# Long cross attentions: the odd steps' scores ahead of their ring units, key projections in even steps

## The chip, the cores and the metric

One Trainium2 chip, one core of it. The metric is the device time of one execution in microseconds. The kernel before took 7869.26 us (median of three runs, 7866.73 to 7894.56).

## The reference

A decoder of four layers over 32 sequences of 100 tokens of width 128. Each layer has a self attention, a cross attention on a context of 1444 rows and a feed-forward block. The cross attentions of layers 0, 1 and 3 are the long ones that matter here; layer 1 has a mask over the context and biases. Layer 0's in the reference:

```python
Q = _split(q @ Wq.T, N_HEADS)      # 16 heads of 8
K = _split(k @ Wq.T, N_HEADS)
V = _split(v @ Wq.T, N_HEADS)
scores = jnp.einsum('bhqd,bhkd->bhqk', Q, K) / jnp.sqrt(jnp.asarray(d_k, Q.dtype))
attn = jax.nn.softmax(scores, axis=-1)
out = jnp.einsum('bhqk,bhkd->bhqd', attn, V)
```

Layer 3's has 8 heads of 16. Per sequence that is 100 x 1444 scores for each head, their softmax, and the sum of values.

## The kernel before

The whole decoder is one program of twelve stages in a row, with activations kept on the chip. The long cross attentions are one function, `cross_attention`, called as s1x (layer 0), s4x (layer 1, masked) and s10x (layer 3). It treats the 32 sequences ("batches") one after the other.

Queries and keys are split into bf16 parts whose products are stacked along the rows of the matmul. For 16 heads that needs 48 rows a head, so two heads lie above each other in the array (rows 0 and 64, `X == 2`, 8 pairs); for the 8 heads of s10x it needs 96 rows and one head fills the array (`X == 1`). The softmax shifts by the true maximum of each row, so scores are computed twice: once in another layout for the maxima, a batch ahead, and once for the softmax.

A batch is cut into NE steps, 24 in s1x and s4x, 12 in s10x. In step g:

- *Scores* (line 758, in s4x after mask matmuls of line 750): eight matmuls into one of two buffers `sc` of two PSUM banks each. ACT takes their exponential into one of four buffers `p` (line 896). The scores of step g wait for the exponential of step g-2.
- *Ring units* share three PSUM banks, taken in turn. A unit waits until the reader of the unit three before it has read that bank. The maxima are two units a step (line 705), read by DVE (line 977, with mask line 974). Other units come in named steps of the table `AT`: the value projection of the next batch in three parts `V` (line 717, read by ACT, 838), the key projection of the batch three ahead in three parts `K` (line 712, read by ACT, 829 or 831), the transposed shift `s` (721, ACT 843), and the three units of the batch before's output, `Z` (725, DVE), `z` (728, ACT 847 or 849) and `O` (731, DVE).
- *Values* (line 776): in each odd step the sums of values of two earlier steps, 16 fp32 matmuls that stand as 32 in the trace.

The order on PE, and likewise on ACT for the things that it reads, is written out by hand: per step first all ring units of the slot, then the scores, and in odd steps the values. `slots(t)` fills the slots and the class `Ring` computes from that order which bank a unit takes and whom it waits for. The projected keys are split on ACT (`head`, line 814, and `mid`, 818, at the steps of `AT`) and POOL (914, 917), written to DRAM by SP and read back in the stacked layout; SP waits for counts of scores before it loads. The context for the next keys is loaded by SP (line 568) once the last `V` unit is done.

Of the kernel before, what the change touches and what calls it, by code (L numbers as in the profile page):

```python
# [13 lines left out]
ACT = mybir.ActivationFunctionType  # L14
# [7 lines left out]
B, S, D = 32, 100, 128  # L22
# [54 lines left out]
def after(eng, sem, n):  # L77

    if not (isinstance(n, int) and n <= 0):
        eng.wait_ge(sem, n)  # L80
# [348 lines left out]
def cross_attention(nc, name, G, I, acc, src, H, wq, bq, wk, bk, wv, bv, wo, bo, masked):  # L429
# [16 lines left out]
    X = 2 if RQ <= 61 else 1  # L446
    P = H // X
    RS = RQ + 3
    NE = H * NCH // 8
    NQ = H // 4  # L450
    PQ = 4 // X
    NP = 4
    assert X == 2 or not masked
    AHEAD = 3 if X == 2 else 1
    TURN = (P - AHEAD) * NE // P - (0 if X == 2 else 1)
    AT = {"Z": 3, "z": 5, "O": 7, "s": TURN + 5, "V": (2, 4, 6), "K": (12, 13, 14), "head": 16, "mid": 21} if X == 2 else \
         {"Z": 3, "z": 4, "O": 5, "s": TURN + 1, "V": (2, 4, 5), "K": (6, 7, 8), "head": 9, "mid": 11}
    scale = 1.0 / float(np.sqrt(d))

# [3 lines left out]
    def slots(t):  # L463

        out = [[] for _ in range(NE)]
        if t <= B - 2:
            own = max_units(1, range(AHEAD, P))
            for g in range(TURN):
                out[g] += own[len(own) * g // TURN:len(own) * (g + 1) // TURN]
            out[AT["s"]].append((("s",), "act"))  # L470
            for n, g in enumerate(AT["V"]):
                out[g].append((("V", n), "act"))
        if t <= B - 3:
            more = max_units(2, range(AHEAD))
            for g in range(TURN, NE):
                n = g - TURN
                out[g] = more[len(more) * n // (NE - TURN):len(more) * (n + 1) // (NE - TURN)] + out[g]
        if t <= B - 4:
            for n, g in enumerate(AT["K"]):
                out[g].append((("K", n), "act"))  # L480
        if t >= 1:
            out[AT["Z"]].append((("Z",), "dve"))
            out[AT["z"]].append((("z",), "act"))
            out[AT["O"]].append((("O",), "dve"))
        return out
# [9 lines left out]
    with Stage(nc, name) as st:  # L495
# [14 lines left out]
        p = [st.sb(f"p{j}", [KC, 2, 4 * S]) for j in range(NP)]  # L510
# [7 lines left out]
        z = st.sb("z", [S, D])  # L518
# [12 lines left out]
        sc = [st.ps(f"sc{j}", [128, 2, BANK]) for j in range(2)]  # L531
# [152 lines left out]
        def _(pe):  # L684
# [102 lines left out]

            def body(b, j):
                for g, slot in enumerate(slots(b)):
                    for unit, _ in slot:  # L790
                        ring_unit(b, j, unit)
                    scores(b, j, g)
                    if g == 1 and b >= 1:
                        values(b - 1, 1 - j, NE - 2)
                        values(b - 1, 1 - j, NE - 1)
                    elif g % 2 == 1 and g > 1:
                        values(b, j, g - 3)
                        values(b, j, g - 2)
# [9 lines left out]
        @block.scalar  # L808
        def _(act):
            def head(b, j):  # L810

                act.wait_ge(ring_act, plan.get(b - 3, ("K", 2), "read") if b >= 2 else plan.get(-1, (f"K{b}", 2), "read"))
                after(act, k_out, 96 * b)
                nc.scalar.activation(kpart[0][:, 0:S2], k[:, :], ACT.Copy).then_inc(k_head, 1)

            def mid(b, j):
                act.wait_ge(k_used, b + 1)
                nc.scalar.activation(kpart[1][:, 0:S2], krest[:, :], ACT.Copy).then_inc(k_mid, 1)

            def ring_unit(t, j, unit):  # L820
                bank = ring[plan.get(t, unit, "bank")]
                kind = unit[0]
                if kind in ("K", "K0", "K1"):
                    if unit[1] == 0:
                        after(act, k_used, t + 3 if kind == "K" else int(kind[1]))
                    act.wait_ge(ring_full, plan.get(t, unit, "full"))
                    at, w = SEGS[unit[1]]
                    if bk is not None:
                        m = nc.scalar.activation(k[:, at:at + w], bank[:, 0:w], ACT.Identity, bias=bias[:, 1:2])
                    else:  # L830
                        m = nc.scalar.activation(k[:, at:at + w], bank[:, 0:w], ACT.Copy)
                elif kind == "V":
                    if unit[1] == 0:
                        after(act, pv_done, t * NE)
                    act.wait_ge(ring_full, plan.get(t, unit, "full"))
                    c0 = unit[1] * 4
                    for n, c1, c2 in ((KC, 0, 3), (LAST, 3, 4)) if unit[1] == 2 else ((KC, 0, 4),):
                        m = nc.scalar.activation(v1[1 - j][0:n, c0 + c1:c0 + c2, :, 0:d].rearrange("p c h f -> p (c h) f"),
                                                 bank[0:n, c1 * D:c2 * D].rearrange("p (x f) -> p x f", f=d), ACT.Copy)
                elif kind == "s":  # L840
                    after(act, shift_in, 16 * X * (t + 1))
                    act.wait_ge(ring_full, plan.get(t, unit, "full"))
                    m = nc.scalar.activation(shiftT[:, :], bank[0:3 * H, 0:S // 2].bitcast(BF16), ACT.Copy)
                elif kind == "z":
                    act.wait_ge(ring_full, plan.get(t, unit, "full"))
                    if bv is not None:
                        m = nc.scalar.activation(zT[:, :], bank[:, 0:S], ACT.Identity, bias=bias[:, 3:4])
                    else:
                        m = nc.scalar.activation(zT[:, :], bank[:, 0:S], ACT.Copy)
                m.then_inc(ring_act, 1)  # L850

            def query_head(g):
                act.wait_ge(q_full, g + 1)
                if bq is not None:
                    nc.scalar.activation(qpart[0][:, g * GT:(g + 1) * GT], sc[g % 2][:, g // 2 % 2, 0:GT], ACT.Identity, bias=bias[:, 0:1]).then_inc(q_head, 1)
                else:
                    nc.scalar.activation(qpart[0][:, g * GT:(g + 1) * GT], sc[g % 2][:, g // 2 % 2, 0:GT], ACT.Copy).then_inc(q_head, 1)

            def query_mid(g):
                act.wait_ge(q_rest, g + 1)  # L860
                nc.scalar.activation(qpart[1][:, g * GT:(g + 1) * GT], qrest[g % 2][:, :], ACT.Copy).then_inc(q_mid, 1)

            def copy_sums(b):
                act.wait_ge(pv_done, (b + 1) * NE)
                n = H // 4 * S
                nc.scalar.activation(zraw[:, 0:n], zps[:, 0:n], ACT.Copy).then_inc(zraw_done, 1)

            act.wait_ge(weights_in, 16 * len(loads))
            query_head(0)
            for g in range(1, NG):  # L870
                query_head(g)
                query_mid(g - 1)
            query_mid(NG - 1)
            act.wait_ge(cleared, CLEARS)
            for unit, reader in START:
                if reader == "act":
                    ring_unit(-1, 1, unit)
                    if unit == ("K0", 2):
                        head(0, 0)
                    if unit == ("V", 2):  # L880
                        mid(0, 0)
                    if unit == ("K1", 2):
                        head(1, 1)
                        mid(1, 1)
                    if unit == ("K", 2):
                        head(2, 0)
                        mid(2, 0)

            def body(b, j):
                for g, slot in enumerate(slots(b)):  # L890
                    for unit, reader in slot:
                        if reader == "act":
                            ring_unit(b, j, unit)
                    act.wait_ge(sc_full, b * NE + g + 1)
                    after(act, pv_done, b * NE + g - 3)
                    nc.scalar.activation(p[g % NP][:, :, :], sc[g % 2][:, :, 0:4 * S], ACT.Exp, scale=scale).then_inc(exp_done, 1)  # L896
                    if g == 1 and b >= 1:
                        copy_sums(b - 1)
                    if g == AT["head"] and b <= B - 4:
                        head(b + 3, 1 - j)  # L900
                    if g == AT["mid"] and b <= B - 4:
                        mid(b + 3, 1 - j)

            for b in range(B):
                body(b, b % 2)
            copy_sums(B - 1)
            ring_unit(B, 0, ("z",))

# [1928 lines left out]
```

## Time and profile before

| | us |
|---|---|
| median of three runs | 7869.26 |
| profiled execution | 7881.51 |
| its span | 7879.7 |
| PE busy / DVE / ACT | 6686.8 / 4501.1 / 3936.3 |
| L974 DVE, maxima of s4x, 1536 times | 929.1 |
| L977 DVE, maxima of s1x, 1536 times | 915.0 |
| L896 ACT, exponentials of s4x, 768 times | 637.0 |

The span is the time from the first to the last instruction. Busy times are unions of intervals per engine; matmuls are pipelined and their ends are modelled, so a matmul's interval can hold time in which it waited. A row of the view in order of time has its start, its length, the engine, the line, what it writes and reads, a count, and in brackets the engine's idle time before it with what ended that.

### The profile page before, as it was taken

The numbers are of one execution on the slowest core, as the hardware profiler recorded it, in microseconds if no ns is written. First come the engines' busy times: TensorE is split into PE (matmuls) and PEld (weight loads), VectorE is DVE, ScalarE is ACT, GpSimd is POOL, SyncE is SP. The second block draws the span as 40 slices with busy tenths as digits, with TensorE's granted clock in tenths as the row PEclk, the third lists the DMA queues.
The fourth block names the chain that finished last, engine by engine and source line by source line (L and its number), as shares of the span: only waits on it lengthen the run. The fifth ranks groups of instructions, "written<-read, shape, count | busy, mean of one in ns | idle before, by whom it ended". The sixth has DMA issues, their size and how long they took to land. (4 is left out here: it accounts for less than half of the span.)

```text
span 7879.7 us, 190136 instructions
## 1 busy us (share of the span) xinstructions
PE 6686.8 (85%) x74861; PEld 4111.4 (52%) x74861; DVE 4501.1 (57%) x10642; ACT 3936.3 (50%) x9411; POOL 1381.5 (18%) x922
## 2 busy tenths in 40 slices
PE   7979999997989799999988987787669866777787
PEld 4535555664446366666654445454445534555542
DVE  5758888873456577777753335534437634555531
ACT  4745666662146466666643336542227624555531
POOL 1221111110012234334410002200002202112100
PEclk9988999998999899999989997798559977889886
DMA  0015555540000355555510000052110006666600
GB/s 23 1 58 163 159 153 152 165 130 20 0 11 1 90 156 153 146 157 158 155 43 27 0 6 0 0 183 77 45 41 2 1 30 202 177 177 183 181 27 12
DMA packets 287037, 682.90 MB, mean 87 GB/s; under 512 B 113657, under 2 KB 153078, under 8 KB 279374
## 3 DMA queue, kind: packets, MB, share of 16 engines
q1 hardware_dynamic: 286286, 672.33, 29.6%
q8 instruction: 539, 8.83, 0.5%
q14 instruction: 212, 1.74, 0.1%
HBM read 413.78 MB, written 242.88 MB: 83 GB/s over the span
## 5 line engine op out<-in xcount | busy, mean ns | idle before, releaser
L974 DVE CUSTOM_DVE_ANT_0 s4x_junk<-s4x_ps_ring,s4x_maskb 100x482 f32<-100x482 f32 (+1 forms) x1536 | 929.1, 656 | 332.3 <-PE s4x_ps_ring L705 314.8
L977 DVE TENSOR_REDUCE s1x_seg_max<-s1x_ps_ring 100x1 f32<-100x482 f32 (+1 forms) x1536 | 915.0, 651 | 236.9 <-PE s1x_ps_ring L705 212.6
L896 ACT ACTIVATE s4x_p<-s4x_ps_sc 128x800 f32<-128x800 f32 x768 | 637.0, 837 | 230.3 <-PE s4x_ps_sc L758 229.1
L977 DVE TENSOR_REDUCE s10x_seg_max<-s10x_ps_ring 100x1 f32<-100x482 f32 (+1 forms) x768 | 467.1, 653 | 475.1 <-PE s10x_ps_ring L705 465.6
L896 ACT ACTIVATE s1x_p<-s1x_ps_sc 128x800 f32<-128x800 f32 x768 | 629.7, 836 | 142.4 <-PE s1x_ps_sc L758 137.0
L705 PE MATMUL s1x_ps_ring<-s1x_kst,s1x_qmax 48*100 48x482 bf16 (+1 forms) x1536 | 444.8, 408 | 96.3 <-DVE s1x_seg_max L977 74.7
L705 PE MATMUL s4x_ps_ring<-s4x_kst,s4x_qmax 48*100 48x482 bf16 (+1 forms) x1536 | 412.7, 400 | 33.3 <-DMA s4x_kst<-k_parts 15.9
L371 DVE TENSOR_TENSOR s5f_hid<-s5f_acted,s5f_ps_wt 128x400 f32<-128x400 f32 x288 | 163.9, 571 | 329.4 <-ACT s5f_acted L348 217.9
L776 PE MATMUL s1x_ps_zps<-s1x_p,s1x_v 128*32 128x100 f32 x12288 | 348.7, 254 | 1.7 <-issue 1.6
L776 PE MATMUL s4x_ps_zps<-s4x_p,s4x_v 128*32 128x100 f32 x12288 | 344.5, 252 | 2.0 <-issue 2.0
L758 PE MATMUL s1x_ps_sc<-s1x_qst,s1x_kst 51*128 51x100 bf16 x6144 | 336.2, 207 | 1.6 <-ACT s1x_p L896 1.3
L348 ACT ACTIVATE s5f_acted<-s5f_ps_gate,s5f_b 128x400 f32<-128x400 f32 x288 | 171.1, 594 | 313.7 <-PE s5f_ps_gate L309 311.6
L896 ACT ACTIVATE s10x_p<-s10x_ps_sc 128x800 f32<-128x800 f32 x384 | 309.3, 830 | 23.3 <-PE s10x_ps_sc L758 15.0
L758 PE MATMUL s4x_ps_sc<-s4x_qst,s4x_kst 51*128 51x100 bf16 x6144 | 318.6, 204 | 0.0
L758 PEld LDWEIGHTS s4x_ps_sc<-s4x_qst,s4x_kst 51*128 51x128 bf16 x6144 | 264.0, 94 | 101.9 <-issue 0.2
L750 PE MATMUL s4x_ps_sc<-s4x_maskbT,ident_bf 64*128 64x400 bf16 x1536 | 314.9, 336 | 0.0
L750 PE MATMUL s4x_ps_sc<-s4x_maskbS,s4x_swap 64*128 64x400 bf16 x1536 | 307.9, 328 | 0.0
L758 PEld LDWEIGHTS s1x_ps_sc<-s1x_qst,s1x_kst 51*128 51x128 bf16 x6144 | 230.1, 98 | 124.1 <-issue 56.3
L705 PEld LDWEIGHTS s1x_ps_ring<-s1x_kst,s1x_qmax 48*100 48x100 bf16 x1536 | 143.2, 121 | 264.9 <-DVE s1x_seg_max L977 178.0
L776 PEld LDWEIGHTS s1x_ps_zps<-s1x_p,s1x_v 128*32 128x32 f32 x12288 | 261.9, 110 | 34.3 <-issue 2.7
L712 PE MATMUL s10x_ps_ring<-s10x_ctx,s10x_wk 128*128 128x482 f32 (+1 forms) x192 | 142.8, 843 | 161.2 <-DMA s10x_ctx<-in_ctxT 151.3
L705 PE MATMUL s10x_ps_ring<-s10x_kst,s10x_qmax 96*100 96x482 bf16 (+1 forms) x768 | 254.9, 408 | 27.4 <-DMA s10x_kst<-k_parts 25.3
(668 smaller groups left out, 14750.9 us busy)
## 6 DMA issues: line engine op xcount, KB each, us to landing
k_parts<-s1x_k SPq DMA_DIRECT2D x192, 384.0 KB, 4.9
s1x_kst<-k_parts SPq DMA_DIRECT2D x256, 288.0 KB, 4.9
k_parts<-s4x_k SPq DMA_DIRECT2D x192, 384.0 KB, 5.3
s4x_kst<-k_parts SPq DMA_DIRECT2D x256, 288.0 KB, 5.0
k_parts<-s10x_k SPq DMA_DIRECT2D x192, 384.0 KB, 4.1
s10x_kst<-k_parts SPq DMA_DIRECT2D x64, 1152.0 KB, 7.4
s7xa_ctx<-in_ctx SPq DMA_DIRECT2D x32, 768.0 KB, 4.3
s1x_ctx<-in_ctxT SPq DMA_DIRECT2D x32, 722.0 KB, 5.0
```

Source lines behind the costliest of these rows:

```text
L348: i = nc.scalar.activation(acted[u % 2][:, :], gate_ps[u % 2][:, 0:GT], ACT.Gelu_apprx_tanh, bias=b1_sb[:, u:u + 1])
L371: nc.vector.tensor_tensor(hid[j][:, :], src[:, :], wt_ps[e % 2][:, 0:GT], ALU.mult).then_inc(hid_ready, 1)
L705: m = nc.tensor.matmul(bank[0:S, 0:w], qmax[bj][rows(x, RQ), pair, :], kst[bj][rows(x, RQ), pair, at:at + w], start=True, stop=True)
L712: m = nc.tensor.matmul(bank[:, 0:w], wk_sb[:, :], ctx[bj][:, at:at + w], start=True, stop=True)
L750: nc.tensor.matmul(dst, pick[at, :], tile, start=(y == 0), stop=False, skip_group_check=True)
L758: m = nc.tensor.matmul(sc[g % 2][:, y, slot * S:(slot + 1) * S], kst[j][rows(x, RS), pair, c * KC:(c + 1) * KC], qst[j][rows(x, RS), pair, ...
L776: m = nc.tensor.matmul(zps[32 * n:32 * n + 32, quad * S:(quad + 1) * S], v1_all[j][:, at:at + 32], tile, start=(c == 0), stop=(c == NCH - 1))
L896: nc.scalar.activation(p[g % NP][:, :, :], sc[g % 2][:, :, 0:4 * S], ACT.Exp, scale=scale).then_inc(exp_done, 1)
L974: nc.vector.tensor_tensor_reduce(junk[((3 * pair + sg) * X + x) % 2][:, 0:w], bank[0:S, 0:w], maskb[bj][:, at:at + w], 1.0, -3.0e38, ALU.a ...
L977: nc.vector.tensor_reduce(top, bank[0:S, 0:w], AX.X, ALU.max).then_inc(ring_dve, 1)
```

## The change

Two edits, both in `cross_attention`. On PE and on ACT the order within an odd step is turned round: the scores first (on ACT their exponential first), then the slot's ring units, then the values as before; even steps stay. That holds for s10x too. In the two stages with 24 steps the parts of the key projection go to steps 12, 14 and 16 in place of 12, 13 and 14, and the first splitting copy from 16 to 17.

```diff
-    AT = {"Z": 3, "z": 5, "O": 7, "s": TURN + 5, "V": (2, 4, 6), "K": (12, 13, 14), "head": 16, "mid": 21} if X == 2 else \
+    AT = {"Z": 3, "z": 5, "O": 7, "s": TURN + 5, "V": (2, 4, 6), "K": (12, 14, 16), "head": 17, "mid": 21} if X == 2 else \
          {"Z": 3, "z": 4, "O": 5, "s": TURN + 1, "V": (2, 4, 5), "K": (6, 7, 8), "head": 9, "mid": 11}
...
             def body(b, j):
                 for g, slot in enumerate(slots(b)):
+                    if g % 2 == 1:
+                        scores(b, j, g)
                     for unit, _ in slot:
                         ring_unit(b, j, unit)
-                    scores(b, j, g)
+                    if g % 2 == 0:
+                        scores(b, j, g)
                     if g == 1 and b >= 1:
...
+            def exponentials(b, g):
+                act.wait_ge(sc_full, b * NE + g + 1)
+                after(act, pv_done, b * NE + g - 3)
+                nc.scalar.activation(p[g % NP][:, :, :], sc[g % 2][:, :, 0:4 * S], ACT.Exp, scale=scale).then_inc(exp_done, 1)
...
                 for g, slot in enumerate(slots(b)):
+                    if g % 2 == 1:
+                        exponentials(b, g)
                     for unit, reader in slot:
                         if reader == "act":
                             ring_unit(b, j, unit)
-                    act.wait_ge(sc_full, b * NE + g + 1)
-                    after(act, pv_done, b * NE + g - 3)
-                    nc.scalar.activation(p[g % NP][:, :, :], sc[g % 2][:, :, 0:4 * S], ACT.Exp, scale=scale).then_inc(exp_done, 1)
+                    if g % 2 == 0:
+                        exponentials(b, g)
                     if g == 1 and b >= 1:
```

## Rows read from the trace of the kernel before

**Rows 1.** Busy times by stretch (s1x, s4x, s10x): PE, PEld, DVE, ACT, POOL, clock, DMA.
```profile
629.40:1804.00 1174.60, 1080.09 (x21056) 702.90 (x21059) 927.93 (x1750) 810.24 (x1130) 170.16 (x58) 0.99 0.54 148
2766.30:4065.00 1298.70, 1280.92 (x24140) 844.45 (x24139) 949.10 (x3221) 845.66 (x1130) 480.55 (x148) 1.00 0.54 145
6547.40:7538.00 990.60, 775.01 (x11033) 525.37 (x11036) 503.14 (x1020) 501.28 (x746) 169.67 (x58) 0.89 0.61 177
```

**Rows 2.** Waits in s1x: who waited for whom, us in total, times, longest.
```profile
DVE s1x_seg_max L977 <- PE s1x_ps_ring L705: 190.0, 282, 2.2
...
PE s1x_ps_ring L705 <- DVE s1x_seg_max L977: 73.4, 240, 0.7
...
PEld s1x_ps_sc L758 <- ACT s1x_p L896: 23.9, 40, 0.7
```

**Rows 3.** PE in order of time, s4x, steps 10 and 11 of one batch.
```profile
3405.64 0.41 PE L705 MATMUL s4x_ps_ring<-s4x_kst,s4x_qmax 48*100 48x482 bf16 x2
3405.89 0.33 PE L750 MATMUL s4x_ps_sc<-s4x_maskbT,ident_bf 64*128 64x400 bf16 x2
...
3406.41 0.80 PE L705 MATMUL s4x_ps_ring<-s4x_kst,s4x_qmax 48*100 48x480 bf16 x2
3406.81 0.34 PE L750 MATMUL s4x_ps_sc<-s4x_maskbT,ident_bf 64*128 64x400 bf16 x1
...
3407.66 0.89 PE L776 MATMUL s4x_ps_zps<-s4x_p,s4x_v 128*32 128x100 f32 x32
3408.49 0.41 PE L705 MATMUL s4x_ps_ring<-s4x_kst,s4x_qmax 48*100 48x482 bf16 x2
```

**Rows 4.** DVE in order of time, s4x, the same two steps.
```profile
3406.09 0.66 DVE L974 CUSTOM_DVE_ANT_0 s4x_junk<-s4x_ps_ring,s4x_maskb 100x482 f32<-100x482 f32 x1 [0.44 <-PE s4x_ps_ring L705]
...
3406.67 0.66 DVE L974 CUSTOM_DVE_ANT_0 s4x_junk<-s4x_ps_ring,s4x_maskb 100x482 f32<-100x482 f32 x1
```

**Rows 5.** PE in order of time, s1x, steps 8 and 9.
```profile
1200.94 0.41 PE L705 MATMUL s1x_ps_ring<-s1x_kst,s1x_qmax 48*100 48x480 bf16 x2
...
1201.37 0.36 PE L705 MATMUL s1x_ps_ring<-s1x_kst,s1x_qmax 48*100 48x482 bf16 x1
...
1203.43 0.41 PE L705 MATMUL s1x_ps_ring<-s1x_kst,s1x_qmax 48*100 48x482 bf16 x2
```

**Rows 6.** DVE in order of time, s1x, step 7.
```profile
1199.22 1.23 DVE L977 TENSOR_REDUCE s1x_seg_max<-s1x_ps_ring 100x1 f32<-100x482 f32 x2 [0.47 <-PE s1x_ps_ring L705]
```

**Rows 7.** PE in order of time, s1x: pair, V, Z, z, O, K.
```profile
1189.61 0.41 PE L705 MATMUL s1x_ps_ring<-s1x_kst,s1x_qmax 48*100 48x480 bf16 x2
1189.97 1.16 PE L717 MATMUL s1x_ps_ring<-s1x_wv,s1x_ctx 128*128 128x128 f32 x8
...
1191.88 0.64 PE L725 MATMUL s1x_ps_ring<-ident,s1x_zraw 128*100 128x128 f32 x4 [0.15 <-ACT s1x_v L838]
...
1195.74 0.31 PE L728 MATMUL s1x_ps_ring<-ident,s1x_z 100*128 100x100 f32 x1
...
1199.43 0.47 PE L731 MATMUL s1x_ps_ring<-s1x_zT,s1x_wo 128*128 128x100 f32 x2 [0.22 <-ACT s1x_v L838]
...
1210.53 1.07 PE L712 MATMUL s1x_ps_ring<-s1x_ctx,s1x_wk 128*128 128x480 f32 x2
```

**Rows 8.** Line 843 (one shift copy a batch), s4x: ns min/median/max, first and last start.
```profile
L843 ACT ACTIVATE s4x_shiftT<-s4x_ps_ring x32: 231/248/248, 2756.2 to 4034.8; 48x100 bf16<-48x100 bf16 x32
```

**Rows 9.** PE in order of time, s1x, step 0 of two batches in a row.
```profile
1187.11 0.41 PE L705 MATMUL s1x_ps_ring<-s1x_kst,s1x_qmax 48*100 48x482 bf16 x2
...
1224.27 0.41 PE L705 MATMUL s1x_ps_ring<-s1x_kst,s1x_qmax 48*100 48x482 bf16 x2
```

**Rows 10.** Groups by line, s1x from 700 to 1700 us: count, busy, mean ns, idle before.
```profile
L914 POOL TENSOR_TENSOR s1x_krest<-s1x_k 128x1444 f32<-128x1444 f32 x26 | 76.2, 2932 | 722.2 <-ACT s1x_k L814 722.2
```

**Rows 11.** PE in order of time, s10x, the first key projection of a batch.
```profile
7048.36 1.94 PE L712 MATMUL s10x_ps_ring<-s10x_ctx,s10x_wk 128*128 128x482 f32 x2 [3.84 <-DMA s10x_ctx<-in_ctxT]
```

**Rows 12.** ACT in order of time, s1x, two exponentials in a row.
```profile
1212.11 1.56 ACT L896 ACTIVATE s1x_p<-s1x_ps_sc 128x800 f32<-128x800 f32 x2
```

## The prediction

> **What bounds the kernel now.** I read the long stages first, since the edit touches only the three cross attentions. Busy times by stretch [rows 1] show their lengths, 1174.6 us (s1x), 1298.7 us (s4x) and 990.6 us (s10x). In s4x PE looks full (1280.9 us busy), in s1x nearly so (1080.1), DVE stands at 928 and 949, ACT below both, and the granted clock is 1.00 or 0.99 (2.4 GHz) in the two long ones. In s10x it is 0.89 and no engine is full.
>
> Then the waits of s1x [rows 2]: DVE waits 190.0 us for maxima from PE in 282 pieces, and PE waits 73.4 us for DVE to hand a ring bank back, in 240. Both wait for each other within one stage: neither is the bound throughout, so what matters is how the order of PE's program spaces the maxima.
>
> Then PE and DVE in order of time, in two steps without other units. In s4x [rows 3] the pair of maxima of the even step goes out at 3405.64 and the scores at 3405.89, 0.25 later: the two matmuls of a pair run side by side. The scores take 0.52 (to 3406.41). The odd step's pair follows at once, but the second of it, the fourth unit of the two steps, starts only at 3406.81: three banks, and the first unit's bank comes back 0.72 us after DVE began on it at 3406.09 [rows 4]. Then 0.85 for that unit and the scores, 0.83 for the values (3407.66 to 3408.49): 2.85 us for two steps. DVE needs 4 x 0.58 (3406.09 to 3406.67) = 2.32. The gap in front of the odd pair holds only scores, 0.52; that in front of the even pair holds scores and values, about 1.5. DVE therefore starves once and holds PE once in each two steps. In s1x [rows 5] the same two steps take 2.49 (1200.94 to 1203.43), pair and scores 0.43 together; DVE needs 4 x 0.57 = 2.28 (two maxima in 1.23 us, the second 0.66) [rows 6].
>
> **The change, part by part.** No matmul, copy or transfer is added or removed; the units of the ring keep their order but for two key projections. What moves is the place of 12 of 24 scores in a sequence (6 of 12 in s10x). PE's period of two steps becomes: odd pair, values, even pair, scores, scores. Now 0.83 of values stands in front of the even pair and two scores in front of the odd one.
>
> *Plain period in s4x.* A pair followed by an fp32 group takes 0.36 (1189.61 to 1189.97) [rows 7]; I use 0.34 to 0.36. PE: 0.34 + 0.83 + 0.25 + 0.52 + 0.52 = 2.46. DVE starts 0.45 after the pair's issue [rows 3, 4], its bank is back 0.72 later, at 1.17: just when the third unit wants to go. DVE's 2.32 is shorter, so PE sets 2.46: 0.39 less than 2.85.
>
> *Plain period in s1x.* PE 0.34 + 0.83 + 0.24 + 0.19 + 0.19 = 1.79, DVE 2.28. DVE becomes the bound, as long as the third unit comes in time. That loop is: bank back (0.71 after DVE's start on the third unit), second unit of the next pair to third unit 1.17, issue to DVE 0.44: 2.32. I take 2.31: 0.18 less than 2.49.
>
> *Even steps with a V or K unit* (a fp32 projection of the context, ring units too). V is busy 1.16 and K 1.07, the next group starting about 0.07 before the end, as for the values (0.89 busy, 0.83 to the next): 1.09 and 1.00 [rows 7, 3]. The unit is the third after the odd pair's second, whose bank is back at 0.45 + 0.58 + 0.72 = 1.75 of the period; PE is there at 0.34 + 0.83 + 0.34 = 1.51. A new wait of 0.24, with two steps' scores, and behind those their exponentials, queued after it. K period in s4x 1.75 + 1.00 + 1.04 = 3.79, V 3.88; in s1x 1.72 + 1.00 + 0.38 = 3.10, and up to 0.5 more where DVE enters with work in hand (the first K, and the third, after the shift arithmetic).
>
> *Steps 3, 5, 7* carry Z (0.57), z (0.24), O (0.40) [rows 7] behind the odd pair. The z copy on ACT now stands behind that step's exponential; V2 needs its bank. In s1x that ends 2.04 us into the period, where PE would arrive at 2.02: nothing.
>
> Unit by unit with these numbers a batch becomes, in s4x: 3.88 (V0) + 4.43 (Z, V1) + 4.30 (z, V2) + 3.02 (O) + 3 x 3.79 (K) + 2.93 (s, with its own wait) + 4 x 2.46 = 39.8 against 41.25 now (31 shift copies apart, 2756.2 to 4034.8) [rows 8]: 1.5 less. All of it comes from the five periods without V, K, Z, z or O; the seven others give 0.5 back. In s1x: 3.71 + 3.71 + 3.62 + 2.27 + (3.62 + 3.10 + 3.55) + 2.77 + (2.29 + 1.77 + 2.42 + 2.31) = 35.1 against 37.16 (1187.11 to 1224.27) [rows 9]: 2.0 less. The 1.77 is a period in which PE, not DVE, is last, after a K.
>
> 29 of 32 batches have all steps: s1x -59, s4x -43.
>
> *The keys' move* (12, 13, 14 to 12, 14, 16; the first splitting copy on ACT from 16 to 17). It lengthens nothing by itself: the second copy stays at step 21, two periods (about 4.7 us) behind the first, and POOL's subtraction between the two takes 2.93 us [rows 10], with POOL free before it. Were POOL late, ACT would wait in step 21 with the last exponentials behind. SP's key transfers follow that second copy and the counts of scores, which come no later.
>
> *s10x* gets the order too, with its keys unmoved. There PE stands idle for the context in front of K0, 3.84 us in this batch [rows 11], and that transfer goes out only when V2 (step 5) has ended. The scores of step 5 filled this idle time; now they stand in front of V2. Price: at most 0.38 a batch (twice the 0.19 of s1x, since all eight matmuls use the same rows; an estimate), at least 0 where SP comes to that transfer late anyway. I take half: +6 us.
>
> Sum: -59 - 43 + 6 = -96. The profiled execution took 7881.5 us, so 7785 like for like; it is 12 us above the median of 7869.3 of the runs shown, against which I predict **7773 us**.
>
> A busy share speaks against s4x: 1280.9 of 1298.7 us of PE leaves 17.8 us [rows 1]. But the row at 3406.41 counts two matmuls as 0.80 us busy where a pair elsewhere is 0.41 [rows 3]: the wait for the bank is inside "busy". The Trainium skill, "Perfetto Trace Analysis", section "Identifying the Most-Contended Engine", says that matmul occupancy is no good measure of how near TensorE is to its limit; the row agrees. By the busy share the sum would be -59 - 18 + 6 = -71 instead of -96.
>
> **The rivals.**
> *PE is full in s4x* (the busy share is right): 7798 us. For it: 17.8 us idle. Against it: the 0.80 us row.
>
> *The gain is given back at V and K.* Four maxima now meet three banks in a row around the values, and nine units a batch (V, K, Z, z, O) stand among them. If each waits 0.2 us longer than I have it, a mean of 1.8 a batch over both stages (104 us) is gone: 7877 us. For it: PE's 240 waits for DVE in s1x [rows 2], and the 0.24 that I already book. Against it: each of these waits follows from DVE's start times, which the rows give.
>
> *The waits at V and K do not come.* Without 0.21 to 0.24 at seven units a batch, 29 x 7 x 0.45 = 91 us more: 7682 us. For it: DVE may enter these periods with less in hand. Against it: DVE has 2.28 of work in a period of 2.31.
>
> *The odd scores wait for ACT* (slower). There are two score buffers; an odd step's scores need the exponential of the step two before it, and now follow the even ones by 0.2 to 0.5 us instead of a whole step. If ACT, with V and K copies, the head and mid copies ahead of its exponentials, is one exponential late at a place, PE stands 0.72 us there (two in 1.56 us, one 0.84) [rows 12], with maxima and values queued behind, and DVE starves. Three places a batch cost more than 1.8; at four: 29 x 2 x 4 x 0.72 = 167, so 7940 us. Against it: PE waits 23.9 us in all for exponentials in s1x, 0.7 a batch [rows 2], and ACT is busy 810 of 1174.6 us [rows 1].
>
> **Chances.** Forecast 0.55 (7735 to 7810 by itself: 0.4 us a batch either way in both stages, and 0 to 11 in s10x), PE full 0.12, given back 0.13, waits that don't come 0.11, ACT late 0.09. The first, second and fourth are faster by over 0.5% (39 us, about what a measurement can tell from no change): 0.78. Same 0.13, slower 0.09. The range 7680 to 7860 takes in the rival below and most of the way to no change; it leaves out the slower case, most of "given back" and a little of the lowest.
>
> **What would show it.** In order of time two scores groups stand back to back; two plain steps take 2.46 in s4x (third and fourth units together again) and about 2.3 in s1x with DVE without gaps. DVE's wait for PE falls in s4x, PE's wait for DVE in s1x moves to V and K. A batch is 39.8 and 35.1 us, one of s10x longer by some 0.2. Wrong it would be if the odd scores show a wait for exponentials, or if plain steps shorten and K or V periods grow by as much.

## The result, and the profile after

The changed kernel takes 7756.43 us (median of 4 runs, 7750.74 to 7764.04) against 7871.1 us of the kernel before beside it: ratio 0.9849, 95% interval 0.9828 to 0.987. That is 115 us less; 7773 was predicted, in a range of 7680 to 7860. The profiled execution took 7764.04 us, its span is 7762.2 us. In the rows below the lines of the kernel after are shifted: the maxima's reads are L983 (s4x) and L986 (s1x), the exponentials L869, the head's copy L817. PEld is PE's loading of weights.

Busy times by stretch, s1x, s4x and s10x (PE, PEld, DVE, ACT, POOL, clock, DMA), as in [rows 1]:

```profile
627.80:1740.00 1112.20, 1048.15 (x21064) 661.98 (x21067) 922.69 (x1750) 779.94 (x1130) 170.36 (x58) 0.99 0.58 157
2704.50:3949.00 1244.50, 1210.20 (x24139) 789.12 (x24135) 950.59 (x3221) 810.04 (x1131) 480.59 (x148) 1.00 0.56 151
6436.90:7420.00 983.10, 766.97 (x11044) 516.93 (x11043) 504.76 (x1020) 492.86 (x746) 169.77 (x58) 0.89 0.61 178
```

The stretches are 62.4, 54.2 and 7.5 us shorter at the same clock, 124.1 together; the span is 117.5 shorter, so the rest of the program is 6.6 us longer in this pair of profiles. VectorE's busy time has hardly moved. PE's has fallen by 32 and 71 us in s1x and s4x though no matmul is gone: "busy" held waits for a bank, as in the row of 0.80 of [rows 3]. That row is two records of 0.36 and 0.40 us that start 0.39 apart, where the two of an unhindered pair start together: the record of the first covers the wait of the second.

Waits in s1x and s4x (who waited for whom: us in total, times, longest):

```profile
DVE s1x_seg_max L986 <- PE s1x_ps_ring L705: 154.9, 281, 2.2
PEld s1x_ps_ring L712 <- DVE s1x_seg_max L986: 36.8, 84, 1.4
PE s1x_ps_ring L705 <- DVE s1x_seg_max L986: 19.3, 100, 0.9
PEld s1x_ps_sc L758 <- ACT s1x_p L869: 18.6, 73, 0.5
...
DVE s4x_junk L983 <- PE s4x_ps_ring L705: 237.9, 218, 3.5
...
PEld s4x_ps_ring L712 <- DVE s4x_seg_max L983: 38.0, 83, 0.6
PEld s4x_ps_sc L750 <- ACT s4x_p L869: 0.2, 1, 0.2
```

In s4x before, VectorE's wait was

```profile
DVE s4x_junk L974 <- PE s4x_ps_ring L705: 309.3, 459, 1.8
```

VectorE waits 71 us less for maxima in s4x, and 35 us less in s1x than in [rows 2]. In s1x PE waits for VectorE at a pair 19.3 us instead of 73.4, and new waits stand where they were booked, at the key projections (L712: 36.8 us, 5.9 before). Scores wait for exponentials less than before (18.6 against 23.9).

PE in order of time, s4x, two plain steps (steps without other units), where [rows 3] had 2.85 us, and the two with K0:

```profile
3200.78 0.41 PE L705 MATMUL s4x_ps_ring<-s4x_kst,s4x_qmax 48*100 48x482 bf16 x2
3201.03 0.33 PE L750 MATMUL s4x_ps_sc<-s4x_maskbT,ident_bf 64*128 64x400 bf16 x2
...
3201.55 0.33 PE L750 MATMUL s4x_ps_sc<-s4x_maskbT,ident_bf 64*128 64x400 bf16 x2
...
3202.08 0.37 PE L705 MATMUL s4x_ps_ring<-s4x_kst,s4x_qmax 48*100 48x480 bf16 x2
3202.37 0.89 PE L776 MATMUL s4x_ps_zps<-s4x_p,s4x_v 128*32 128x100 f32 x32
3203.20 0.41 PE L705 MATMUL s4x_ps_ring<-s4x_kst,s4x_qmax 48*100 48x482 bf16 x2
3203.78 1.08 PE L712 MATMUL s4x_ps_ring<-s4x_ctx,s4x_wk 128*128 128x482 f32 x2 [0.17 <-DVE s4x_seg_max L983]
3204.79 0.34 PE L750 MATMUL s4x_ps_sc<-s4x_maskbT,ident_bf 64*128 64x400 bf16 x2
...
3205.84 0.37 PE L705 MATMUL s4x_ps_ring<-s4x_kst,s4x_qmax 48*100 48x482 bf16 x2
```

The plain period is 3200.78 to 3203.20, 2.42 us. The odd step's pair is one row of 0.37, where "busy" was 0.80 before. The key projection starts 0.58 after its pair. A pair ahead of an fp32 group was booked at 0.34, which leaves a wait of 0.24; the row's bracket shows 0.17 of idle time, from the end of the pair's record on, ended by VectorE. That period, odd pair to odd pair (3202.08 to 3205.84), is 3.76.

The same in s1x, one plain period, 1066.59 less 1064.28 = 2.31 us:

```profile
1064.28 0.36 PE L705 MATMUL s1x_ps_ring<-s1x_kst,s1x_qmax 48*100 48x482 bf16 x1
1064.83 0.40 PE L705 MATMUL s1x_ps_ring<-s1x_kst,s1x_qmax 48*100 48x482 bf16 x1 [0.18 <-DVE s1x_seg_max L986]
1065.16 0.89 PE L776 MATMUL s1x_ps_zps<-s1x_p,s1x_v 128*32 128x100 f32 x32
1065.98 0.41 PE L705 MATMUL s1x_ps_ring<-s1x_kst,s1x_qmax 48*100 48x482 bf16 x2
1066.22 0.53 PE L758 MATMUL s1x_ps_sc<-s1x_qst,s1x_kst 51*128 51x100 bf16 x16
1066.59 0.36 PE L705 MATMUL s1x_ps_ring<-s1x_kst,s1x_qmax 48*100 48x480 bf16 x1
```

The odd pair is still split, its second matmul 0.55 us behind the first: here VectorE, not PE, sets the period. One batch of each stage, first exponential to first exponential of the next, in ACT's rows:

```profile
1087.11 0.84 ACT L869 ACTIVATE s1x_p<-s1x_ps_sc 128x800 f32<-128x800 f32 x1 [0.22 <-PE s1x_ps_sc L758]
1122.14 0.84 ACT L869 ACTIVATE s1x_p<-s1x_ps_sc 128x800 f32<-128x800 f32 x1 [0.23 <-PE s1x_ps_sc L758]
3183.80 0.84 ACT L869 ACTIVATE s4x_p<-s4x_ps_sc 128x800 f32<-128x800 f32 x1 [0.51 <-PE s4x_ps_sc L758]
3223.22 0.84 ACT L869 ACTIVATE s4x_p<-s4x_ps_sc 128x800 f32<-128x800 f32 x1 [0.52 <-PE s4x_ps_sc L758]
```

35.03 us in s1x (37.15 before) and 39.42 in s4x (41.26); these are also the medians over the stages, and "a batch" below is always that median. A stretch of steps is timed in the same way, from the exponential of its first step to that of the step behind its last.

### The profile page after: what moved, and what is told of

The parts are those of the page before. It is cut to its first block and busy times, and to the rows that moved or that the text cites. A ratio compares the mean times of both kernels' runs of the same rounds, so it can differ in the third digit from the quotient of the medians.

```text
span 7762.2 us, 190136 instructions
## 1 busy us (share of the span) xinstructions
PE 6575.5 (85%) x74861; PEld 4006.6 (52%) x74861; DVE 4500.9 (58%) x10642; ACT 3862.1 (50%) x9411; POOL 1382.5 (18%) x922
## 5 line engine op out<-in xcount | busy, mean ns | idle before, releaser
L983 DVE CUSTOM_DVE_ANT_0 s4x_junk<-s4x_ps_ring,s4x_maskb 100x482 f32<-100x482 f32 (+1 forms) x1536 | 929.9, 656 | 277.0 <-PE s4x_ps_ring L705 243.0
L986 DVE TENSOR_REDUCE s1x_seg_max<-s1x_ps_ring 100x1 f32<-100x482 f32 (+1 forms) x1536 | 909.7, 652 | 179.8 <-PE s1x_ps_ring L705 177.7
L986 DVE TENSOR_REDUCE s10x_seg_max<-s10x_ps_ring 100x1 f32<-100x482 f32 (+1 forms) x768 | 468.5, 653 | 466.8 <-PE s10x_ps_ring L705 449.9
L869 ACT ACTIVATE s4x_p<-s4x_ps_sc 128x800 f32<-128x800 f32 x768 | 601.6, 836 | 122.8 <-PE s4x_ps_sc L758 121.7
L869 ACT ACTIVATE s1x_p<-s1x_ps_sc 128x800 f32<-128x800 f32 x768 | 599.0, 836 | 66.0 <-PE s1x_ps_sc L758 65.4
L705 PE MATMUL s4x_ps_ring<-s4x_kst,s4x_qmax 48*100 48x482 bf16 (+1 forms) x1536 | 342.6, 394 | 19.1 <-DMA s4x_kst<-k_parts 16.2
L869 ACT ACTIVATE s10x_p<-s10x_ps_sc 128x800 f32<-128x800 f32 x384 | 298.6, 831 | 10.1 <-PE s10x_ps_sc L758 9.9
L776 PEld LDWEIGHTS s4x_ps_zps<-s4x_p,s4x_v 128*32 128x32 f32 x12288 | 259.3, 110 | 76.1 <-issue 68.0
L758 PEld LDWEIGHTS s4x_ps_sc<-s4x_qst,s4x_kst 51*128 51x128 bf16 x6144 | 231.9, 94 | 110.1 <-issue 1.1
L758 PE MATMUL s4x_ps_sc<-s4x_qst,s4x_kst 51*128 51x100 bf16 x6144 | 278.0, 204 | 0.0
L750 PE MATMUL s4x_ps_sc<-s4x_maskbT,ident_bf 64*128 64x400 bf16 x1536 | 271.3, 334 | 0.3 <-issue 0.3
L750 PE MATMUL s4x_ps_sc<-s4x_maskbS,s4x_swap 64*128 64x400 bf16 x1536 | 266.8, 329 | 0.2 <-issue 0.2
L712 PE MATMUL s10x_ps_ring<-s10x_ctx,s10x_wk 128*128 128x482 f32 (+1 forms) x192 | 137.0, 811 | 152.2 <-DMA s10x_ctx<-in_ctxT 141.2
L323 PE MATMUL s5f_ps_out<-s5f_hid,s5f_w 128*128 128x400 f32 x576 | 256.3, 526 | 11.1 <-DVE s5f_hid L371 5.2
L923 POOL TENSOR_TENSOR s1x_krest<-s1x_k 128x1444 f32<-128x1444 f32 x32 | 93.8, 2932 | 943.4 <-ACT s1x_k L817 943.4
```

The lines of the kernel that those rows point to most:

```text
L323: m = nc.tensor.matmul(out_ps[:, 0:GT], w2_sb[:, e, c, :], hid[u % 2][:, :], start=(u == 0 and b2 is None), stop=(u == UNITS - 1))
L705: m = nc.tensor.matmul(bank[0:S, 0:w], qmax[bj][rows(x, RQ), pair, :], kst[bj][rows(x, RQ), pair, at:at + w], start=True, stop=True)
L712: m = nc.tensor.matmul(bank[:, 0:w], wk_sb[:, :], ctx[bj][:, at:at + w], start=True, stop=True)
L750: nc.tensor.matmul(dst, pick[at, :], tile, start=(y == 0), stop=False, skip_group_check=True)
L758: m = nc.tensor.matmul(sc[g % 2][:, y, slot * S:(slot + 1) * S], kst[j][rows(x, RS), pair, c * KC:(c + 1) * KC], qst[j][rows(x, RS), pair, ...
L776: m = nc.tensor.matmul(zps[32 * n:32 * n + 32, quad * S:(quad + 1) * S], v1_all[j][:, at:at + 32], tile, start=(c == 0), stop=(c == NCH - 1))
```

## The experiments

The experiments were run in three groups, in which the kernel before took 7876, 7865 and 7864 us. Each ratio is to the kernel before of its own group; where two experiments differ by less than their intervals, the lengths of the batches decide.

**Which part brings it.** The order alone: the change with one line set back.

```
-    AT = {..., "K": (12, 14, 16), "head": 17, ...} if X == 2 else \
+    AT = {..., "K": (12, 13, 14), "head": 16, ...} if X == 2 else \
```

> The new order of the odd steps alone; the key projections of s1x and s4x are back in steps 12, 13 and 14, the head in 16. Theory (a unit at V or K waits 0.24 us for the bank only where it stands right behind the maxima pair, in an even step; in the odd step 13 the scores now stand ahead of the pair, and K1 comes to a bank that is free): s4x is some 0.6 us a batch shorter than in the kernel after, s1x some 0.2: about 7733 us, 7715 to 7750. Rival (the move of the key projections brings part of the gain, since three of them in a row starve VectorE): slower than the kernel after, 7770 to 7800, with the K1 step of s4x at over 4.0 us.

Measured: 7771.32 us, ratio to the kernel before 0.9874 (0.9858 to 0.9891); 35.63 us a batch in s1x, 39.67 in s4x. Both batches are longer than after the whole change (the intervals of the totals overlap), so the theory, by which the keys' move only costs, missed, and the rival's total came. The rival's reason holds in part only: steps 12 and 13 with K1 and K2 do take 4.53 us, but the two behind them are 1.22 shorter (2.55 against 3.77), and from the exponential of step 12 to that of step 16 s4x takes 7.08 us against 7.54: the projections in a row are the shorter way. Steps 16 to 19 give 0.71 back (6.04 against 5.33). ACT in order of time, there:

```profile
3229.13 0.84 ACT L869 ACTIVATE s4x_p<-s4x_ps_sc 128x800 f32<-128x800 f32 x1 [0.98 <-PE s4x_ps_sc L758]
3229.87 1.40 ACT L817 ACTIVATE s4x_k<-s4x_k 128x1444 bf16<-128x1444 f32 x1
3231.16 2.46 ACT L869 ACTIVATE s4x_p<-s4x_ps_sc 128x800 f32<-128x800 f32 x3
```

The head's copy (L817) stands between the exponentials of steps 16 and 17. In the new order these two would follow each other 0.73 us apart; here they start 2.03 apart, and those of steps 17 to 19 follow in one row of three. PE's scores of step 19 wait for the exponential of step 17:

```profile
3232.05 0.34 PE L750 MATMUL s4x_ps_sc<-s4x_maskbT,ident_bf 64*128 64x400 bf16 x2 [0.54 <-ACT s4x_p L869]
```

In s4x this wait comes 29 times, once for each head's copy, 15.7 us in all. In the kernel after, the copy stands behind such a pair, and the wait is gone:

```profile
3213.06 1.56 ACT L869 ACTIVATE s4x_p<-s4x_ps_sc 128x800 f32<-128x800 f32 x2
3214.51 1.41 ACT L817 ACTIVATE s4x_k<-s4x_k 128x1444 bf16<-128x1444 f32 x1
3215.81 1.57 ACT L869 ACTIVATE s4x_p<-s4x_ps_sc 128x800 f32<-128x800 f32 x2
```

The keys' move alone, with the old order:

```
-    AT = {..., "K": (12, 13, 14), "head": 16, ...} if X == 2 else \
+    AT = {..., "K": (12, 14, 16), "head": 17, ...} if X == 2 else \
```

> The move of the key projections alone, with the old order in every step (maxima pair, other units, scores). Theory (in the old order a projection with a plain step before and behind it fills part of the wait for the ring's banks instead of coming after another projection): at most 0.45 us a batch in s4x and 1.2 us in s1x, together up to 48 us less than before: 7823 to 7871, taken at 7840; a plain period of s4x stays at 2.85 and of s1x at 2.49. Rival (the move is half of the gain): under 7815. Rival (the move costs, because the head's copies come later): over 7880.

Measured: 7846.23 us, ratio 0.9962 (0.9948 to 0.9976); 36.55 and 41.03 us a batch, 0.60 and 0.23 less than before; plain periods 2.49 and 2.85 as before. As expected: about 30 of the 115 us.

To part the head from the projections, the order with K in 12, 13, 14 and the head in 17, and the kernel before with only the head moved:

```
-    AT = {..., "K": (12, 14, 16), "head": 17, ...} if X == 2 else \
+    AT = {..., "K": (12, 13, 14), "head": 17, ...} if X == 2 else \
```

> The new order with the key projections in steps 12, 13 and 14 as in the kernel before, but the head's copy in step 17 as in the kernel after. Theory (what the order alone lacked against the kernel after is the head in an even step: its copy of 1.30 us stands between two exponentials that would follow each other in 0.73 us; the projections in three steps in a row are themselves the shorter way by 0.47 us a batch in s4x and 0.4 in s1x): 25 us less than the kernel after, 7715 to 7740, with 38.9 us a batch in s4x and 34.6 in s1x. Rival (the projections' places are what counts): as with the order alone, 7765 to 7775, 39.67 and 35.63 a batch.

```
-    AT = {..., "K": (12, 13, 14), "head": 16, ...} if X == 2 else \
+    AT = {..., "K": (12, 13, 14), "head": 17, ...} if X == 2 else \
```

> The kernel before with the head's copy in step 17 instead of 16 and nothing else. Theory (the move of the key projections gained 30 us only because the head moved with them): 0.43 us a batch less in s4x, 0.9 in s1x, 40 us less than the kernel before: 7825 to 7845, more than the move of the keys and the head together brought. Rival (the keys' places gave those 30 us): within 10 us of the kernel before.

Measured: the first 7752.16 us (expected 7715 to 7740, a miss), ratio 0.9862 (0.9845 to 0.9878), 35.37 us a batch in s1x (expected 34.6, the miss) and 38.95 in s4x (expected 38.9). The second 7865.01 us, ratio 1.0004 (0.9995 to 1.0014), 37.15 and 41.26 a batch: nothing, against an expected 40 us. So in the old order the head's place alone is worth nothing: steps 16 to 19 of s4x take 5.94 us with it in 16 and in 17. The 30 us of the keys' move need the move of the projections (that move with the head left in 16 was not run). In the new order the head counts: 0.72 us a batch in s4x and 0.26 in s1x. The projections' places there are worth 0.34 in s1x, and cost 0.46 in s4x. In s1x the projections in a row do save 0.42 from the exponential of step 11 to that of step 16, but the period of steps 18 and 19 grows by as much and more (2.32 instead of 1.59).

**Whether it is VectorE's time.** The two kernels with every maxima read cut to a quarter, in all three cross attentions. That leaves out three quarters of the maxima. The exponential's scale is 0 there, and its time the same as before (837 ns, the median in s1x):

```
-  nc.vector.tensor_tensor_reduce(junk[...][:, 0:w], bank[0:S, 0:w], ...
+  nc.vector.tensor_tensor_reduce(junk[...][:, 0:w // 4], bank[0:S, 0:w // 4], ...
...
-  nc.vector.tensor_reduce(top, bank[0:S, 0:w], AX.X, ALU.max)
+  nc.vector.tensor_reduce(top, bank[0:S, 0:w // 4], AX.X, ALU.max)
```

> The kernel before with VectorE reading only the first quarter of each maxima segment in all three cross attentions, which leaves out three quarters of the maxima (the exponential's scale is 0 there, so that it stays finite). Theory (the old order loses because VectorE, at 0.58 us a segment, has not read the bank when PE comes back to it after 0.52 us of scores): with a read of about 0.25 us the wait goes, a plain period of s4x falls from 2.85 to about 2.45 and of s1x from 2.49 to about 2.05; some 7600 to 7650 us. Rival (the old order costs PE itself, by the change between kinds of matmul, whatever VectorE does): s4x at 2.75 or more a plain period.

> The kernel after with the same quarter reads and scale (three quarters of the maxima left out). Theory (the new order gains only by giving VectorE time): in s4x nearly nothing is left of the gain against the kernel before with quarter reads: a plain period of 2.40 to 2.42 against 2.45, under 0.6 us a batch instead of 1.85. Rival (PE's own order gains): 0.39 us a plain period and 1.8 us a batch remain. In s1x up to 0.3 us a plain period may remain, since there the exponentials come next (0.73 us each).

PE in order of time in s4x, old order with quarter reads: even pair, odd pair, next even pair:

```profile
3130.64 0.41 PE L705 MATMUL s4x_ps_ring<-s4x_kst,s4x_qmax 48*100 48x480 bf16 x2
...
3131.41 0.42 PE L705 MATMUL s4x_ps_ring<-s4x_kst,s4x_qmax 48*100 48x482 bf16 x2
...
3133.11 0.41 PE L705 MATMUL s4x_ps_ring<-s4x_kst,s4x_qmax 48*100 48x482 bf16 x2
```

and VectorE in the same steps, two reads of 120 columns:

```profile
3131.08 0.28 DVE L974 CUSTOM_DVE_ANT_0 s4x_junk<-s4x_ps_ring,s4x_maskb 100x120 f32<-100x120 f32 x1 [1.45 <-PE s4x_ps_ring L705]
...
3131.29 0.28 DVE L974 CUSTOM_DVE_ANT_0 s4x_junk<-s4x_ps_ring,s4x_maskb 100x120 f32<-100x120 f32 x1
```

The old order's plain period falls from 2.85 to 2.47, with the odd pair at 0.42 where it was 0.80. The new order with quarter reads:

```profile
3079.90 0.41 PE L705 MATMUL s4x_ps_ring<-s4x_kst,s4x_qmax 48*100 48x482 bf16 x2
...
3082.31 0.41 PE L705 MATMUL s4x_ps_ring<-s4x_kst,s4x_qmax 48*100 48x482 bf16 x2
```

That is 2.41: of the gain of 0.43 a plain period (2.85 to 2.42), 0.06 is left, so PE gains nearly nothing by its own order there; and 2.41 is nearly the 2.42 of full reads, so in s4x after the change VectorE no longer counts in a plain period. A batch keeps 1.08 us (38.52 against 37.44), more than the 0.6 expected; 0.51 of it lies in steps 18 and 19 (2.84 against 2.33), behind the head, which is still in 16 in the one and in 17 in the other. The single times are 7637.17 and 7568.32 us: 69 of the 115 us are left, and most of that is s1x, which keeps 1.52 us of its 2.12 a batch (33.82 against 32.30).

A plain period of s1x is 2.12 in the old order and 1.93 in the new, so its gain of 0.19 is as large as with full reads (0.18). The odd pairs there, first the old order with quarter reads, then the new:

```profile
1040.41 0.75 PE L705 MATMUL s1x_ps_ring<-s1x_kst,s1x_qmax 48*100 48x482 bf16 x2
```

```profile
1022.92 0.57 PE L705 MATMUL s1x_ps_ring<-s1x_kst,s1x_qmax 48*100 48x482 bf16 x2
```

Both rows are longer than the 0.37 to 0.41 of a pair that does not wait. From the even pair (at 1039.99 and 1022.32) to the second matmul of the odd pair it is 0.78 us in both orders with quarter reads, and 1.15 in both with full reads (medians): that is when the first bank comes back. PE is at the odd pair after 0.43 us in the old order and after 0.61 in the new one. So the wait is 0.35 and 0.17 with quarter reads, 0.72 and 0.55 with full ones: the short read shortens it and does not end it. The new order puts 0.18 us of scores into that wait instead of behind it, and this is its gain in s1x at either read length. In s4x the two scores are longer (PE is at the odd pair after 1.29), and the wait is gone.

**Whether it is the spacing of the pairs, or the early scores.** Scores first in the even steps as well:

```
-                    if g % 2 == 1:
+                    if X == 2 or g % 2 == 1:
                         scores(b, j, g)
...
-                    if g % 2 == 0:
+                    if X == 1 and g % 2 == 0:
                         scores(b, j, g)
```

and the exponentials likewise.

> The kernel after with the scores ahead of the maxima pair in the even steps of s1x and s4x too. Theory (what counts is how evenly the pairs lie among the other matmuls: here pair, scores, pair, scores and values follow each other again as in the old order, 0.52 and 1.34 us between the pairs of s4x, where the kernel after has 1.04 and 0.82): the gain of the order is gone: plain periods of 2.85 in s4x and 2.49 in s1x, about as with the keys' move alone, 7830 to 7860. Rival (what counts is that scores come early, and exponentials with them): as in the kernel after or faster, at most 7760, 2.42 and 2.31 a plain period.

Measured: 7807.58 us, ratio 0.9918 (0.9898 to 0.9938). PE in order of time, s4x, the odd pairs of two plain steps:

```profile
3234.70 0.80 PE L705 MATMUL s4x_ps_ring<-s4x_kst,s4x_qmax 48*100 48x482 bf16 x2
...
3237.52 0.80 PE L705 MATMUL s4x_ps_ring<-s4x_kst,s4x_qmax 48*100 48x480 bf16 x2
```

The 0.80 is back, the plain period is 2.82 (2.47 in s1x). All scores stand ahead of their pair here, and the plain steps are as slow as in the old order: the spacing decides. The total is 22 us below the range expected: a batch is 35.97 and 40.44 us, 0.6 less in both stages than with the keys' move alone. Most of that lies outside the plain steps, which are 0.03 shorter; what brings it was not looked into.

**s10x.** The change in s1x and s4x alone:

```
-                    if g % 2 == 1:
+                    if X == 2 and g % 2 == 1:
                         scores(b, j, g)
...
-                    if g % 2 == 0:
+                    if X == 1 or g % 2 == 0:
                         scores(b, j, g)
```

> The change in s1x and s4x alone; s10x keeps the old order. Theory of the prediction (the new order lets V2 come later there and costs 6 us): 6 us less than the kernel after, about 7750. Theory after the two traces (V2 is late by 0.5 us, but the wait for the context's transfer takes it up, and K0 gains 0.2 us a batch): the stretch from first to last scores of s10x goes back from 982 to 990, and the time is 4 to 8 us more than the kernel after, about 7763. s1x and s4x as in the kernel after, within 3 us each.

Measured: 7746.92 us, ratio 0.984 (0.9823 to 0.9856); from first to last scores s10x takes 977.0 us, where 990 was expected. Its ratio and that of the kernel after (0.9849) differ by less than either interval, so the times tell neither theory from the other. What the profiles add is the scatter: with full reads and the old order that stretch took 989.7, 975.6, 977.0 and 972.2 us, with the new one 971.4 to 985.2 in eight profiles, means 978.6 and 979.7. The order makes no difference there that these runs can tell.

**The bank wait at V and K.** The units of the even steps ahead of the pair, first in s1x and s4x, then in s4x alone (`if masked`):

```
+        if X == 2:
+            for g in range(0, NE, 2):
+                out[g].sort(key=lambda u: u[0][0] == "m")
```

> The kernel after with the V, K and s units of the even steps placed ahead of the maxima pair instead of behind it, in s1x and s4x (the order there becomes: unit, maxima pair, scores). Theory (the unit's wait of 0.24 us for the bank that VectorE has yet to read is path time of PE in s4x, where PE sets the period): seven such waits a batch go in s4x (39.4 to 37.7 us), about 0.7 us a batch in s1x; together some 70 us less than the kernel after, 7670 to 7720. Rival (VectorE gets the pair one unit later, 0.6 us, its own gap moves there and nothing is gained): 7745 to 7770. Rival (the odd step's scores then stand behind VectorE's late maxima and the ring loses what it had won): over 7775.

> The kernel after with V, K and s ahead of the maxima pair in the even steps of s4x alone. Theory (in s4x PE sets the period and the bank wait behind the pair is its loss; in s1x VectorE does, and a unit ahead of the pair only keeps VectorE waiting): s4x 38.45 us a batch, s1x 35.03 as in the kernel after; 26 us less than the kernel after, 7722 to 7740. Rival (what s1x lost is lost to the code that grows, or to chance of a profile): s1x at over 35.5 a batch, or a time of over 7745.

Measured: in both stages 7768.83 us (expected 7670 to 7720, a miss), ratio 0.9869 (0.9852 to 0.9885), 36.42 and 38.45 us a batch. s4x gains 0.96 (expected 1.7), s1x loses 1.39, where a gain was expected. VectorE's wait for maxima from PE in s1x of that kernel, whose lines stand 3 further down (us in total, times, longest):

```profile
DVE s1x_seg_max L989 <- PE s1x_ps_ring L708: 205.6, 181, 4.7
```

That is 50.7 us more than after the change, and 29 batches at 1.39 lose 40: in s1x VectorE sets the pace, and a unit ahead of the pair starves it. In s4x alone: 7730.07 us, ratio 0.9833 (0.9817 to 0.985), 35.03 and 38.45 a batch, as expected.

Then the same (units first in s4x alone) with K in 12, 13, 14 in both stages:

> Both: head in 17 with the key projections in 12, 13, 14 (s1x and s4x), and the units ahead of the maxima pair in the even steps of s4x. Theory (the two gains lie in different steps but for K1, which in the odd step has no wait to lose): about 50 us less than the kernel after, 7690 to 7720, with s4x at 38.0 to 38.2 a batch and s1x at 34.6. Rival (VectorE becomes the bound of s4x and the gains do not add): 7720 to 7735, s4x at 38.4 or more.

Measured: 7752.88 us, ratio 0.9859 (0.9841 to 0.9878), 35.38 and 39.03 a batch. A miss (expected 7690 to 7720): with all three projections in a row the one in step 14, ahead of its pair, costs 1.11 us (steps 14 and 15 take 3.66 instead of 2.55).

**The best of it.** In s4x K in 12, 13, 14, and only V0 to V2 and K0 ahead of the pair; s1x as after the change:

```
-    AT = {..., "K": (12, 14, 16), "head": 17, ...} if X == 2 else \
+    AT = {..., "K": (12, 13, 14) if masked else (12, 14, 16), "head": 17, ...} if X == 2 else \
...
+        if masked:
+            for g in AT["V"] + AT["K"][:1]:
+                out[g].sort(key=lambda u: u[0][0] == "m")
```

> The kernel after with, in s4x alone, the key projections in 12, 13 and 14 and the V units and K0 ahead of the maxima pair. Theory (summing the steps: K in 12, 13, 14 is worth 0.46 us a batch there, V0 to V2 ahead 0.81, K0 ahead 0.35; K2 ahead in step 14 cost 1.1 and stays behind): s4x 37.8 us a batch, s1x 35.03; some 40 us less than the kernel after, 7705 to 7725. Rival (what is won at V and K0 comes back at the next step's wait): s4x at 38.4 or more, 7730 to 7745.

Measured: 7714.4 us, ratio 0.9801 (0.9783 to 0.982), below both kernels: 150 us less than the one before. One batch of s4x is 37.95:

```profile
3165.62 0.84 ACT L872 ACTIVATE s4x_p<-s4x_ps_sc 128x800 f32<-128x800 f32 x1 [0.51 <-PE s4x_ps_sc L761]
3203.57 0.84 ACT L872 ACTIVATE s4x_p<-s4x_ps_sc 128x800 f32<-128x800 f32 x1 [0.52 <-PE s4x_ps_sc L761]
```

In this kernel the second to eighth batch of s4x take 38.3 to 41.9 us before the steady length comes, 12.5 us in all (3.8 in the kernel after); why was not looked into.

## Why the prediction was right

**Where the gain comes from.** "All of it comes from the five periods without V, K, Z, z or O; the seven others give 0.5 back." By the exponentials, steps 8, 9 and 16 to 23 of s4x take 2.2 us less (14.80 to 12.58) and the fourteen others 0.4 more. In s4x the quarter reads show that VectorE's reading time is the condition: with short reads the order brings nearly nothing. In s1x, where they leave the gain, the wait of the odd pair's second matmul shows it (0.72 to 0.55 us, and 0.35 to 0.17 with short reads). In both the kernel with all scores first shows that the spacing of the pairs, not the early scores, is what counts in the plain steps. One reading was off without entering the sum: the gap in front of the even pair was put at about 1.5, and its scores and values are 0.52 and 0.82, 1.34 together.

**The terms.** From first to last scores s1x is 62.6 us shorter (predicted 59) and s4x 54.0 (predicted 43). A batch of s1x came out at 35.03 (35.1), with a plain period of 2.31 (2.31). s4x is the term that was too small: 39.41 instead of 39.8, made of many small sizes. The plain period is 2.42 instead of 2.46, because a pair ahead of the fp32 values takes 0.29 there (3202.08 to 3202.37 above) and not the 0.34 that I used, near the 0.36 of s1x in [rows 7]; each K period is 3.77 instead of 3.79, V0 3.85 instead of 3.88, and the last four periods together 10.16 instead of 10.31.

**s10x (+6) failed.** V2 does end later: from the end of K2 to the end of V2 a batch takes 17.0 us instead of 16.5, a little over the highest price that I gave. But K0 then follows 6.6 and 6.3 us behind V2 (means over 29 batches) in two profiles of the new order, and 7.0 to 7.3 in the four of the old. PE is still idle there for the context's transfer, as in [rows 11]; K0 of one batch after the change:

```profile
6900.60 1.95 PE L712 MATMUL s10x_ps_ring<-s10x_ctx,s10x_wk 128*128 128x482 f32 x2 [4.26 <-DMA s10x_ctx<-in_ctxT]
```

So the delay is taken up in that idle time. This was the lower bound, and the term is 0 as far as these runs can tell. The 7.8 us that s10x is shorter are within the scatter of that stage.

**The keys' move** was costed at nothing beyond its place in the sum. Its pieces are larger than that says, and partly cancel: with the new order, moving the head brings 0.26 and 0.72 us a batch (s1x, s4x), moving the projections 0.34 and -0.46. The head's part I did not see, though the rival of the late ACT describes it: the new order lets two exponentials follow each other, and a copy between them lengthens the chain that sets the period, while behind the pair it lies in ACT's own wait for scores. The order with the old places is worth 1.52 and 1.59.

**The rivals.** "PE is full in s4x" fell: its busy time itself went down by 71 us. The Trainium skill, "Perfetto Trace Analysis", section "Identifying the Most-Contended Engine", distrusts matmul occupancy because pipelined matmuls look too small in it; here occupancy erred to the other side, with waits covered by "busy" records. "Waits at V and K do not come" fell: the projection at 3203.78 waited for VectorE, 0.17 us by its bracket and 0.24 by the booked start. "The gain is given back at V and K" fell: s4x gives back 0.4 of its 2.2 a batch. "The odd scores wait for ACT" fell for the whole change: scores wait for exponentials 18.6 us in s1x and 0.2 in s4x. But its mechanism is real: with the head left in 16 it came at one place a batch, the row at 3232.05, and moving the head by one step took it away. The forecast gave that move no part in it.

## What to carry to other kernels

Where two engines pass a small ring of buffers, look at the spacing of the producer's entries, not only at their number: with the same work, 0.52 and 1.34 us of other matmuls between pairs cost 2.85 us a period, and 1.04 and 0.82 cost 2.42. Which engine sets the period (here VectorE in s1x, PE in s4x) decides whether a filler belongs before or behind the ring's entry, so two stages with the same code can want opposite orders. A shorter read on the consumer shows whether the ring is the limit only if it is short enough to end the wait (it was in s4x, not in s1x): look at the wait itself. After a reordering, look again at copies that were free: one that stood in a wait may now stand between two instructions that have become neighbours.

## What the runs showed of the hardware that was not expected

One masked maxima read of 482 columns takes 0.58 us to the next [rows 4] and one of 120 columns 0.21 (3131.08 to 3131.29), so a quarter of the columns costs a good third: on a line through these two, (0.58 - 0.21) / 362 is 1.02 ns a column, and 0.09 us remain.

The stage whose projections wait for a transfer (s10x, the one with DMA at 0.61 of its engines) varies by 18 us between profiles in which its code is the same (972.2 to 989.7), while the steady batch of s1x and s4x repeats to 0.01 us (35.03 to 35.04 in four kernels with the same s1x). No run here shows why.
